# Cross-attention and expert layers: attention written out, its placings and its normalisation moved to ScalarE

## The chip, the cores and the metric

One core of a Trainium2 chip runs the whole program in one launch. The metric is the device time of that launch in microseconds, the median of several runs. The engines named below are TensorE (PE; its weight loads PEld), VectorE (DVE), ScalarE (ACT), GpSimd (POOL) and SyncE (SP, which only issues transfers here).

## What is computed

Two layers, each a cross-attention and an expert network, over x of 4 batches x 1024 tokens x 256, with 77 context rows of 192 per batch. All is float32. `_layernorm` has no scale or bias.

```python
def _L0_xattn_ref(x, context, Wq, Wk, Wv, Wo, bo):      # 8 heads of 64; L1: the same with 16
    q = (x @ Wq).reshape(B, Nq, HEADS, DIM_HEAD)
    k = (context @ Wk).reshape(B, context.shape[1], HEADS, DIM_HEAD)
    v = (context @ Wv).reshape(B, context.shape[1], HEADS, DIM_HEAD)
    sim = jnp.einsum('bihd,bjhd->bhij', q, k) * SCALE
    attn = jax.nn.softmax(sim, axis=-1)
    out = jnp.einsum('bhij,bjhd->bihd', attn, v)
    out = out.reshape(B, Nq, HEADS * DIM_HEAD)
    return out @ Wo + bo
...
x = x + _L0_xattn_ref(_layernorm(x, axis=-1), ctx_768, ...)
x = x + _L0_ffn_ref(_layernorm(x, axis=-1), ...)      # 2 of 8 experts per batch, gelu
x = x + _L1_xattn_ref(_layernorm(x, axis=-1), ctx_768, ...)
x = x + _L1_ffn_ref(_layernorm(x, axis=-1), ...)      # 16 experts choose 64 tokens each
```

## The kernel before

`build` runs four phases one after the other: `attention_phase` for layer 0 (tiles named a0), `ffn0_phase`, `attention_phase` for layer 1 (a1) and `expert_choice_phase`. Only `attention_phase` is touched by the change.

An attention phase works in **passes** of eight token tiles of 128 tokens (NT = 8). A pass takes one batch and one group of eight heads: layer 0 has 8 heads and so 4 passes, layer 1 has 16 heads and so 8 passes, two for each batch. One token tile of a pass is a **step**, counted by k. The softmax over 77 context rows of eight heads is 616 columns wide. The key side is folded ahead of time: g = Wq K^T and v = V Wo, per batch and group, so that a step is scores = xn g, softmax, and probabilities times v. Products that must be exact to float32 are split in a high and a low part (`_hi`, `_lo`, type fp32r), three matmuls for each product. ScalarE writes the high part out of PSUM, VectorE subtracts it for the low part.

The work of step k on each engine, in its order:

- TensorE: a **prep** (two transposes of the normalised tile of step k+2 into `misc_bank`, L468), the **scores** of k (12 matmuls, L490), a **fold** (one of the uses of `misc_bank` that compute g or v for the next pass: `setup`, L270 for K, L278 for V), the transposes of the probabilities of k-2 (L501), and **attend** for k-3 (15 matmuls, L512). The fold matmuls are plain float32, and each is recorded as two pieces. There are four K folds, then three V folds with 6, 8 and 2 pieces, in the first seven steps of a pass. In a step without a prep the fold stands ahead of the scores.
- ScalarE: xT_hi of the prep (L545), g_hi or v_hi of the fold (L285, L288), `probT_copy` of k-2 (four copies, L562 and L563) and exp of k (L554).
- VectorE: statistics of a finished tile (L646, L650; for layer 0's batches 2 and 3 also `bare_stats`, L329, two in each step of the first pass, and `take_mean` in the steps 8 and 9, L335 to L338), **normalise** of k+3 (L600), the residual of k-4 (L641), xT_lo of the prep (L589), the score maximum of k (L607), the sum of k-1 (L626), the low part of the fold (L293, L298), the reciprocal of k-1 and the subtraction of the maximum (L618). At step 4 of a pass it then places K and V for the pass after next (`place_k`, L306, into kdiag, and `place_v`, L314, into vdiag: two copies each of 64 partitions x 308).
- GpSimd: the probabilities of k-1 divided by their sum (L729), pT_lo of k-2 (L735), the output bias added to the tile of k+2 (`add_bo`, L742, with a one-column operation of `wait_apart` ahead of it, L84).

Preps stand in every pass of layer 0, and in the first pass of each batch of layer 1. `misc_bank` is one PSUM bank: each of its uses on TensorE waits (`misc_free`) until VectorE has taken the low part of the use before. The tiles xn, mx, sm, rc and pT have two buffers, ex has four. Ahead of the loop a first block projects K and V and does the folds of the first pass in several banks (`first_bank`); it ends with a barrier of the engines.

In code the passes are taken two at a time: `body(it, first, last)` is two passes. Layer 0 has two bodies, both written out. Layer 1 has four: `bodies_of` writes out the first and the last, and runs the two between as a loop of the engine:

```python
            body(0, first=True, last=bodies == 1)
            if bodies > 3:
                with engine.Fori(1, bodies - 1) as it:
                    body(it, first=False, last=False)
```

Of the kernel before, what the change touches and what calls it, by code (L numbers as in the profile page):

```python
# [100 lines left out]
def attention_phase(pr, name, heads, kT, vT, bo_in, load=None):  # L101
# [14 lines left out]
    bodies = B * groups // 2  # L116
    UB = 2 * NT
    PREPS = NT * (2 // groups)
    AHEAD = 2
    LAG_T, LAG_AV, LAG_RES, LAG_ST, LAG_AG, LAG_FIN = 2, 3, 4, 6, 8, 9  # L120
    STEPS = UB + LAG_FIN + 1
    ROUTER_AT = 12
    PLACE_AT = NT // 2

    def place(it, k):

        shift, kk = divmod(k, UB)
        p, t = divmod(kk, NT)
        return ((it + shift) * 2 + p if groups == 1 else it + shift), p, t

    def prep_due(k):

        return groups == 1 or k % UB < NT

    def prep_count(it, k):
        return it * PREPS + (k if groups == 1 else k // UB * NT + k % UB)

    with ExitStack() as ctx:
# [30 lines left out]
        power = sb("power", [P, NT])  # L169
        if load:  # L170
# [34 lines left out]
        first_bank = [pr.bank[j] for j in (4, 5, 6, 7, 0, 1, 4, 3, 2)]  # L205
        CPB = 4


        V_USES = [(c, min(2, NCH - c)) for c in range(0, NCH, 2)]
# [3 lines left out]
        def uses_of_step(it, k, last):  # L213

            uses = []
            if prep_due(k + AHEAD) and not (last and k + AHEAD >= UB):
                uses.append(("prep", k + AHEAD))
            if k % NT < SETUP and not (last and k >= NT):
                uses.append(("setup", k // NT + 1, k % NT))
            return uses  # L220

        FIRST_USES = [("setup", 0, j) for j in range(SETUP)] + [("prep", k) for k in range(AHEAD)]
        PER_BODY = PREPS + 2 * SETUP

        def numbered(it, last):

            at, out = len(FIRST_USES) + it * PER_BODY, []
            for k in range(UB):
                now = []
                for use in uses_of_step(it, k, last):  # L230
                    now.append((at, use))
                    at = at + 1
                out.append(now)
            return out

        def bodies_of(engine, body):

            body(0, first=True, last=bodies == 1)
            if bodies > 3:
                with engine.Fori(1, bodies - 1) as it:  # L240
                    body(it, first=False, last=False)
            elif bodies == 3:
                body(1, first=False, last=False)
            if bodies > 1:
                body(bodies - 1, first=False, last=True)

        def finishes(k):

            return groups == 1 or k % UB >= NT
# [5 lines left out]
        def pass_of(it, q):  # L255

            b, p, _ = place(it, q * NT)
            return b, p, (0 if groups == 1 else p)

        def first_preps():  # L260
            return [(at, use) for at, use in enumerate(FIRST_USES) if use[0] == "prep"]

        def setup(pe, it, bank, q, j):

            b, p, g = pass_of(it, q)
            if j < 2 * KD:
                kd, half = divmod(j, 2)
                for k in range(GP // 2):
                    pair = half * GP // 2 + k
                    mm = pe.matmul(bank[:, bass.ts(k, 2 * NC)], wqT[:, g * GP + pair, bass.ts(kd, P)],  # L270
                                   kdiag[:, q % 2, pair, :, :].rearrange("p o j -> p (o j)"), start=True, stop=True)
            else:
                c0, m = V_USES[j - 2 * KD]
                for c in range(c0, c0 + m):
# [1535 lines left out]
```

## Time and profile before

| what | value |
|---|---|
| time, median of 3 runs | 1176.93 us (1174.19 to 1177.87) |
| time of the profiled execution | 1174.7 us |
| its span, first to last instruction | 1172.9 us |
| TensorE busy | 1029.4 us, 88% |
| VectorE busy | 770.0 us, 66% |
| ScalarE busy | 447.0 us, 38% |
| GpSimd busy | 503.5 us, 43% |
| granted TensorE clock, mean | 0.946 of full speed |
| first attention, tiles of a0 | about 42 to 236 us |
| second attention, tiles of a1 | about 638 to 995 us |

A busy share is a mean over stages that have different limits, so a stage is read by its windows and by its timeline. In a timeline each line has the start, the length, the engine, the line of the program, the operation with what it writes and reads, and in brackets how long the engine was idle before and what released it. A matmul's length there overlaps with the next one's start. The clock is given as a share of full speed, where 1.00 is 2.4 GHz and 0.50 is 1.2 GHz.

### The profile page before, as it was taken

The page shows a single profiled execution, that of the slowest core. Times are in us where ns is not written, and L with a number is a line of the kernel's source. Part 1 is how long each engine was busy: PE and PEld are TensorE (multiplying, and loading weights), DVE is VectorE, ACT ScalarE, POOL GpSimd, SP SyncE. Part 2 cuts the span into 40 slices and gives each one's busy share as a digit, 9 for nine tenths or more (in the row PEclk, how much of TensorE's full clock was granted, in tenths as well). Part 3 has the DMA queues.
Part 4 walks back from the last instruction along what each step waited for, and adds up shares of the span by engine and source line. Part 5 has one row for each costly group of instructions (what it writes and reads, how often), then busy time and mean ns, then how long its engine had stood idle before and what let it go on. Part 6 is the DMA issues. An engine that isn't in the chain of part 4 may idle for free. (4 is left out here: it accounts for less than half of the span.)

```text
span 1172.9 us, 19032 instructions
## 1 busy us (share of the span) xinstructions
PE 1029.4 (88%) x6668; PEld 928.1 (79%) x6668; DVE 770.0 (66%) x1889; ACT 447.0 (38%) x964; POOL 503.5 (43%) x529
## 2 busy tenths in 40 slices
PE   7878899849999999999998799999999996809993
PEld 5678799726899999999997689989999996307882
DVE  3589888866576666766745678878978875362221
ACT  3344455333443343333321344544545543302220
POOL 2147678785011001002001255755756775016775
PEclk9899999959999999999999899999999999958997
DMA  9000000022202202202200000000000000915884
GB/s 272 2 1 2 1 1 1 1 73 73 73 3 71 73 1 72 72 0 72 73 1 6 0 1 2 1 1 1 0 0 0 1 1 3 349 57 129 218 208 46
DMA packets 49436, 57.53 MB, mean 49 GB/s; under 512 B 5000, under 2 KB 45520, under 8 KB 49360
## 3 DMA queue, kind: packets, MB, share of 16 engines
q1 hardware_dynamic: 43216, 48.15, 12.9%
q0 software_dynamic: 6144, 8.39, 4.2%
q8 instruction: 45, 0.74, 0.3%
q14 instruction: 31, 0.25, 0.1%
HBM read 43.95 MB, written 12.58 MB: 48 GB/s over the span
## 5 line engine op out<-in xcount | busy, mean ns | idle before, releaser
L1092 ACT ACTIVATE f0.hid<-bank,f0.b 128x512 f32<-128x512 f32 x128 | 88.3, 690 | 230.3 <-PE bank L969 227.2
L84 POOL TENSOR_TENSOR wait_carry<-one 128x1 f32<-128x1 f32 x107 | 22.9, 214 | 310.0 <-DVE f0.xn L1158 149.1
L986 PE MATMUL bank<-f0.w_hi,f0.h_hi 128*128 128x256 f32 x512 | 146.0, 285 | 0.0
L986 PE MATMUL bank<-f0.w_hi,f0.h_lo 128*128 128x256 f32 x512 | 142.8, 279 | 0.0
L986 PE MATMUL bank<-f0.w_lo,f0.h_hi 128*128 128x256 f32 x512 | 142.7, 279 | 0.0
L1177 DVE CAST f0.h_hi<-f0.hid 128x512 fp32r<-128x512 f32 x128 | 56.1, 438 | 123.3 <-ACT f0.hid L1092 123.0
L729 POOL TENSOR_TENSOR a1.ex<-a1.ex,a1.rc 128x616 f32<-128x616 f32 x64 | 77.9, 1217 | 121.5 <-DVE a1.rc L632 121.4
L969 PE MATMUL bank<-f0.xT_hi,f0.w_hi 128*128 128x512 f32 x256 | 101.5, 397 | 8.6 <-DVE f0.w_lo L1171 8.6
L735 POOL TENSOR_TENSOR a1.pT_lo<-a1.pT,a1.pT_hi 128x640 fp32r<-128x640 f32 x64 | 101.6, 1588 | 1.5 <-ACT a1.pT L563 1.5
L969 PE MATMUL bank<-f0.xT_hi,f0.w_lo 128*128 128x512 f32 x256 | 101.7, 397 | 0.0
L969 PE MATMUL bank<-f0.xT_lo,f0.w_hi 128*128 128x512 f32 x256 | 101.5, 396 | 0.0
L986 PEld LDWEIGHTS bank<-f0.w_hi,f0.h_hi 128*128 128x128 f32 x512 | 96.2, 188 | 5.4 <-issue 1.1
L986 PEld LDWEIGHTS bank<-f0.w_hi,f0.h_lo 128*128 128x128 f32 x512 | 96.6, 189 | 3.9
L512 PE MATMUL bank<-a1.v_hi,a1.pT_hi 128*128 128x256 f32 x320 | 96.3, 301 | 3.3 <-POOL a1.pT_lo L735 1.9
L986 PEld LDWEIGHTS bank<-f0.w_lo,f0.h_hi 128*128 128x128 f32 x512 | 96.7, 189 | 0.0
L1179 DVE TENSOR_TENSOR f0.h_lo<-f0.hid,f0.h_hi 128x512 fp32r<-128x512 f32 x128 | 90.2, 705 | 4.4
L512 PE MATMUL bank<-a1.v_hi,a1.pT_lo 128*128 128x256 f32 x320 | 90.6, 283 | 0.0
L512 PE MATMUL bank<-a1.v_lo,a1.pT_hi 128*128 128x256 f32 x320 | 90.5, 283 | 0.0
L490 PE MATMUL bank<-a1.g_hi,a1.xT_hi 128*128 128x308 f32 x256 | 84.6, 330 | 0.0
L607 DVE TENSOR_REDUCE a1.mx<-bank 128x4 f32<-128x308 f32 x128 | 55.2, 473 | 37.1 <-PE bank L490 37.0
L490 PE MATMUL bank<-a1.g_hi,a1.xT_lo 128*128 128x308 f32 x256 | 78.3, 306 | 0.0
L490 PE MATMUL bank<-a1.g_lo,a1.xT_hi 128*128 128x308 f32 x256 | 78.2, 306 | 0.0
(231 smaller groups left out, 2915.9 us busy)
## 6 DMA issues: line engine op xcount, KB each, us to landing
stage<-f_w SPq DMA_DIRECT2D x16, 1024.0 KB, 6.2
f1.w<-f_w SPq DMA_DIRECT2D x48, 256.0 KB, 4.2
x_res<-x_in SPq DMA_DIRECT2D x4, 1024.0 KB, 12.5
xn_rows<-f1c.xn SPq DMA_DIRECT2D x4, 1024.0 KB, 5.4
out<-x_res SPq DMA_DIRECT2D x4, 1024.0 KB, 10.9
stage<-a_wqT SPq DMA_DIRECT2D x1, 1024.0 KB, 5.7
stage<-a_wo SPq DMA_DIRECT2D x1, 1024.0 KB, 9.6
a0.w_next<-a_wk SPq DMA_DIRECT2D x1, 768.0 KB, 9.4
```

The source lines that it names most:

```text
L84: ins = engine.tensor_tensor(spare, self.one[:], self.one[:], ALU.mult)
L490: mm = pe.matmul(score_bank[k % 2][half][:, 0:HALF], xt[:, kd, bass.ts(t, P)], gm[:, p, kd, bass.ts(half, HALF)], start=(i == 0), stop=(i ...
L512: mm = pe.matmul(av_bank[:, 0:D], pt[:, k % 2, bass.ts(c, P)], vm[:, p, c, :], start=(i == 0), stop=(i == 3 * NCH - 1))
L607: rd = dve.tensor_reduce(mx[:, k % 2, bass.ts(half, GH // 2)], score_bank[k % 2][half][:, 0:HALF].rearrange("p (h j) -> p h j", h=GH // 2) ...
L729: pool.tensor_tensor(e3, e3, rc[:, k % 2, :].unsqueeze(2).to_broadcast([P, GH, NC]), ALU.mult).then_inc(mul_done, 1)
L735: pool.tensor_tensor(pT_lo[:, k % 2, :], pT[:, k % 2, :], pT_hi[:, k % 2, :].bitcast(F32), ALU.subtract).then_inc(pT_lo_done, 1)
L969: mm = pe.matmul(h_bank[i % 2][:], w1_of(wt, j, kd, f), xt[:, kd, bass.ts(c, CHK)], start=(n == 0), stop=(n == 3 * KD - 1))
L986: mm = pe.matmul(y_of(i, t), ht[:, i % RING, bass.ts(t, P)], w2_of(wt, j, f), start=(f == 0 and n == 0 and t % 2 == 0), stop=(f == FT - 1 ...
L1092: act.activation(hid[:, i % 2, :], h_bank[i % 2][:], ACT.Gelu, bias=b1[:, j, f:f + 1]).then_inc(gelu_done, 1)
L1177: dve.tensor_copy(h_hi[:, i % RING, :], hid[:, i % 2, :]).then_inc(h_hi_done, 1)
L1179: dve.tensor_tensor(h_lo[:, i % RING, :], hid[:, i % 2, :], h_hi[:, i % RING, :].bitcast(F32), ALU.subtract).then_inc(h_lo_done, 1)
```

## The change

- Both attention stages are written out step by step; `body`, `bodies_of` and the loop go, and steps are counted through by u.
- `place_k` and `place_v` go from VectorE to ScalarE inside the passes: K at step 4 and V at step 5, as activations with Copy, behind the normalisation and ahead of exp. The placings of the first two passes stay on VectorE in the first block.
- The normalisation of a token tile goes from VectorE (tensor_scalar, subtract mean, multiply rstd) to ScalarE as one activation with Identity, scale = rstd and bias = -mean * rstd. Its place in ScalarE's order is behind `probT_copy(k-2)`; in step k it is the tile of k+3, as before. A new tile `minus_mr` holds the bias; VectorE computes it for eight tiles at a time (`shift`).
- The V folds are cut anew: chunks (0, 4), (1), (2), (3), so four uses of 4 pieces, and SETUP is 8 in place of 7. `first_bank` has one bank more.
- TensorE's scores wait only for the prep of their own tile, and at the first step of a pass for its K folds; attend waits for the V folds at the first step of a pass. The folds stand behind the scores in all steps.
- `wait_apart` in this phase becomes a plain wait.

```diff
-        V_USES = [(c, min(2, NCH - c)) for c in range(0, NCH, 2)]
+        V_USES = [(0, NCH - 1)] + [(c,) for c in range(1, NCH - 1)]
...
-            def scores(it, k, ready):
...
-                pe.wait_ge(misc_free, ready + 1)
+            def scores(u):
+                n, t = divmod(u, NT)
                 pe.wait_ge(sub_done, u + 1)
+                if prep_due(u):
+                    pe.wait_ge(misc_free, evicted("prep", u))
+                if t == 0:
+                    pe.wait_ge(misc_free, evicted("setup", n, 2 * KD - 1))
...
+            for k in range(U + LAG_AV):
+                if prep_due(k + AHEAD):
+                    prep(misc_bank, k + AHEAD)
+                if k < U:
+                    scores(k)
+                    if ("setup", k // NT + 1, k % NT) in use_at:
+                        fold(k // NT + 1, k % NT)
+                if 0 <= k - LAG_T < U:
+                    probs_transpose(k - LAG_T)
+                if k >= LAG_AV:
+                    attend(k - LAG_AV)
...
         @block.scalar
...
+            def normalise(u):
+
+                b, _, t = place(u)
+                if u % NT == 0:
+                    act.wait_ge(shift_done, b + 1)
+                if u >= 2:
+                    act.wait_ge(misc_written, use_at["prep", u - 2 if u % NT >= 2 or groups == 1 else u - NT - 2] + 1)
+                i = b * NT + t
+                act.activation(xn[:, u % 2, :], pr.x[:, i, :], ACT.Identity, bias=minus_mr[:, i:i + 1],
+                               scale=pr.rstd[:, i:i + 1]).then_inc(xn_ready, 1)
...
+            for k in range(U + LAG_T):
+                if prep_due(k + AHEAD):
+                    prep_hi(misc_bank, k + AHEAD)
+                if ("setup", k // NT + 1, k % NT) in use_at:
+                    fold_hi(k // NT + 1, k % NT)
+                if k >= LAG_T:
+                    probT_copy(k - LAG_T)
+                if prep_due(k + AHEAD + 1):
+                    normalise(k + AHEAD + 1)
+                if k < U and k % NT == PLACE_AT and k // NT + 2 < passes:
+                    for dst, src in k_parts(k // NT + 2):
+                        act.activation(dst, src, ACT.Copy)
+                if k < U and k % NT == PLACE_AT + 1 and k // NT + 2 < passes:
+                    for dst, src in v_parts(k // NT + 2):
+                        ins = act.activation(dst, src, ACT.Copy)
+                    ins.then_inc(vdiag_ready, 1)
+                if k < U:
+                    exp(k)
...
         @block.vector
...
-            def normalise(it, k, at):
-
-                b, _, t = place(it, k)
-                dve.wait_ge(misc_written, at)
-                dve.tensor_scalar(xn[:, k % 2, :], pr.x[:, b * NT + t, :], pr.mean[:, bass.ds(b * NT + t, 1)],
-                                  pr.rstd[:, bass.ds(b * NT + t, 1)], ALU.subtract, ALU.mult).then_inc(xn_ready, 1)
+            def shift(b):
+
+                if b >= LATE:
+                    dve.wait_ge(bare_rstd_done, b - BARE + 1)
+                part = bass.ts(b, NT)
+                dve.scalar_tensor_tensor(out=minus_mr[:, part], in0=pr.mean[:, part], scalar=-1.0, in1=pr.rstd[:, part],
+                                         op0=ALU.mult, op1=ALU.mult).then_inc(shift_done, 1)
...
-                        if k % NT == PLACE_AT and not last:
-                            place_k(dve, it, k // NT + 2)
-                            place_v(dve, it, k // NT + 2).then_inc(vdiag_ready, 1)
...
             def add_bo(u):
...
-                pr.wait_apart(pool, xn_ready, prep_count(it, k) + 1)
+                pool.wait_ge(xn_ready, prep_count(u) + 1)
```

## Rows read from the trace of the kernel before

**Rows 1.** The page, part 1: TensorE's busy time, share and instructions.
```profile
...
PE 1029.4 (88%) x6668; PEld 928.1 (79%) x6668; DVE 770.0 (66%) x1889; ACT 447.0 (38%) x964; POOL 503.5 (43%) x529
...
```

**Rows 2.** Windows by pass: PE, PEld, DVE, ACT, POOL busy; clock, DMA share, GB/s.
```profile
...
48.70:96.70 48.00, 37.33 (x249) 33.82 (x248) 43.54 (x98) 19.58 (x47) 23.80 (x27) 0.95 0.00 1
96.70:146.10 49.40, 42.29 (x304) 40.28 (x304) 43.38 (x122) 22.46 (x55) 32.25 (x35) 0.97 0.00 1
146.10:187.30 41.20, 40.44 (x310) 39.70 (x311) 35.81 (x99) 23.06 (x57) 30.77 (x35) 1.00 0.01 1
...
659.40:701.10 41.70, 35.55 (x250) 33.00 (x249) 33.89 (x80) 20.30 (x46) 22.08 (x23) 0.99 0.00 1
...
740.90:785.50 44.60, 41.73 (x305) 40.55 (x305) 35.65 (x92) 21.98 (x53) 28.56 (x31) 0.96 0.01 1
785.50:824.60 39.10, 38.45 (x291) 37.41 (x290) 32.19 (x77) 20.47 (x49) 24.26 (x20) 1.00 0.00 1
...
908.30:947.80 39.50, 39.40 (x301) 38.64 (x301) 31.70 (x87) 21.60 (x52) 28.17 (x31) 1.00 0.01 2
...
```

**Rows 3.** Timeline, third pass of the second attention: start, length, engine, line [idle, releaser].
```profile
...
763.50 2.44 DVE L306 COPY a1.kdiag<-kT 64x308 f32 x2
...
765.95 1.22 DVE L314 COPY a1.vdiag<-vT 64x308 f32 x2
...
767.92 0.42 DVE L589 TENSOR_TENSOR a1.xT_lo<-bank,a1.xT_hi 128x256 fp32r<-128x256 f32 x1
...
768.40 2.42 PE L278 MATMUL bank<-stage,a1.vdiag 128*128 128x256 f32 x8 [2.77 <-DVE a1.xT_lo L589]
...
```

**Rows 4.** Timeline of VectorE, seventh pass of the second attention: the score maxima.
```profile
...
922.79 0.86 DVE L607 TENSOR_REDUCE a1.mx<-bank 128x4 f32<-128x308 f32 x2 [0.49 <-PE bank L490]
...
927.57 0.86 DVE L607 TENSOR_REDUCE a1.mx<-bank 128x4 f32<-128x308 f32 x2 [0.50 <-PE bank L490]
...
933.11 0.86 DVE L607 TENSOR_REDUCE a1.mx<-bank 128x4 f32<-128x308 f32 x2 [0.60 <-PE bank L490]
...
939.32 0.87 DVE L607 TENSOR_REDUCE a1.mx<-bank 128x4 f32<-128x308 f32 x2 [0.85 <-PE bank L490]
...
```

**Rows 5.** Timeline of one dense step of that pass, TensorE and ScalarE.
```profile
...
917.83 0.69 PE L270 MATMUL bank<-a1.kdiag,stage 128*128 128x154 f32 x4
...
918.35 0.71 PE L501 MATMUL bank<-ident,a1.ex 128*128 128x128 f32 x5
...
919.10 0.60 ACT L562 ACTIVATE a1.pT_hi<-bank 128x512 fp32r<-128x512 f32 x1
...
919.59 0.27 ACT L563 ACTIVATE a1.pT_hi<-bank 128x128 fp32r<-128x128 f32 x1
...
920.23 0.30 ACT L563 ACTIVATE a1.pT<-bank 128x128 f32<-128x128 f32 x1
...
920.69 0.38 PE L468 MATMUL bank<-ident,a1.xn 128*128 128x128 f32 x2
...
920.83 0.39 PE L490 MATMUL bank<-a1.g_hi,a1.xT_hi 128*128 128x308 f32 x1
...
```

**Rows 6.** Groups by line and form, ScalarE: xcount, busy us, mean ns.
```profile
...
L1092 ACT ACTIVATE f0.hid<-bank,f0.b 128x512 f32<-128x512 f32 x128 | 88.3, 690 | 230.3 <-PE bank L969 227.2 <-DVE f0.h_lo L1179 3.1
...
L545 ACT ACTIVATE a1.xT_hi<-bank 128x256 fp32r<-128x256 f32 x32 | 11.8, 370 | 5.0 <-PE bank L468 5.0
...
L554 ACT ACT_TABLE_LOAD x1 | 1.3, 1283 | 0.0
...
```

**Rows 7.** Two lines' instructions: count, ns min/median/max, first and last start.
```profile
...
L600 DVE TENSOR_SCALAR a0.xn<-x_res,mean,rstd x32: 381/400/1659, 42.2 to 204.2; 128x256 f32<-128x256 f32 x32
...
L306 DVE COPY a1.kdiag<-kT x16: 302/825/2049, 639.3 to 891.4; 64x308 f32<-64x308 f32 x8, 64x308 f32 x8
...
```

**Rows 8.** Timeline, first attention, second pass: GpSimd's pT_lo and VectorE's mean copy.
```profile
...
100.05 1.57 POOL L735 TENSOR_TENSOR a0.pT_lo<-a0.pT,a0.pT_hi 128x640 fp32r<-128x640 f32 x1
...
100.11 1.53 DVE L337 COPY mean<-a0.bare_mv 128x8 f32<-128x8 f32 x1
...
```

More of the change, by code:

```diff
@@ L203, in attention_phase, with evicted @@
         av_bank, misc_bank = pr.bank[6], pr.bank[7]
-        first_bank = [pr.bank[j] for j in (4, 5, 6, 7, 0, 1, 4, 3, 2)]
+        first_bank = [pr.bank[j] for j in (4, 5, 6, 7, 0, 1, 4, 5, 3, 2)]
         CPB = 4
-        V_USES = [(c, min(2, NCH - c)) for c in range(0, NCH, 2)]
+        V_USES = [(0, NCH - 1)] + [(c,) for c in range(1, NCH - 1)]
         SETUP = 2 * KD + len(V_USES)
         assert SETUP <= NT
[L213 to L249, printed above, removed]
+        use_at = {}
+        for j in range(SETUP):
+            use_at["setup", 0, j] = len(use_at)
+        for u in range(AHEAD):
+            use_at["prep", u] = len(use_at)
+        for u in range(U):
+            if prep_due(u + AHEAD):
+                use_at["prep", u + AHEAD] = len(use_at)
+            if u % NT < SETUP and u // NT + 1 < passes:
+                use_at["setup", u // NT + 1, u % NT] = len(use_at)
+        def evicted(*use):
+            return use_at[use] + 2
         def vdiag_rows(q, lo, off):
@@ L253, in vdiag_rows, with pass_of, setup @@
             return v[:, :, off:off + NC]
[L255 to L265, printed above, removed]
+        def pass_of(n):
+            return n // groups, n % 2, n % groups
+        def setup(pe, bank, n, j):
+            _, _, g = pass_of(n)
             if j < 2 * KD:
@@ L551, in exp, with prep_hi, fold_hi @@
-            def exp(it, k):
-                u = it * UB + k
+            def prep_hi(bank, u):
+                t = u % NT
+                act.wait_ge(misc_written, use_at["prep", u] + 1)
+                act.activation(xT_hi[:, :, bass.ts(t, P)], bank[:, 0:D].rearrange("p (c t) -> p c t", c=KD),
+                               ACT.Copy).then_inc(misc_hi, 1)
+            def fold_hi(n, j):
+                act.wait_ge(misc_written, use_at["setup", n, j] + 1)
+                setup_hi(act, misc_bank, n, j).then_inc(misc_hi, 1)
@@ L569, in body @@
-            def body(it, first, last):
-                uses = numbered(it, last)
-                for k in range(UB + LAG_T if last else UB):
-                    if k < UB:
-                        for at, use in uses[k]:
-                            misc(it, at, use)
-                    if k >= LAG_T or not first:
-                        probT_copy(it, k - LAG_T)
-                    if k < UB:
-                        exp(it, k)
-            bodies_of(act, body)
+            for u in range(AHEAD):
+                normalise(u)
@@ new lines, in _ @@
+            for u in range(AHEAD):
+                prep_hi(first_bank[SETUP + u], u)
+            normalise(AHEAD)
+            for k in range(U + LAG_T):
[13 more added lines that the diff above has]
+                        ins = act.activation(dst, src, ACT.Copy)
+                    ins.then_inc(vdiag_ready, 1)
+                if k < U:
+                    exp(k)
```

386 lines of the change are left out of this document (170 added, 216 removed).

## The prediction, made before the changed kernel was timed

> **What bounds the kernel now.** The page comes first: TensorE is busy 88% of the span [rows 1], so time is gained only where it waits. The windows by pass (eight token tiles each) say where. Two passes of the second attention do the same work, the third and the seventh: 44.6 us against 39.5, with 41.73 and 39.40 us of TensorE busy and a granted clock of 0.96 and 1.00. In the first attention the first two passes take 48.0 and 49.4 us, the third 41.2 [rows 2]. What the longer ones have and the others don't is the placing of kdiag and vdiag for the pass after next (`place_k`, `place_v`, at step 4 of a pass).
>
> The timeline around one placing shows the wait: two kdiag copies from 763.50 to 765.94, two vdiag copies to 767.17, then VectorE's backlog, down to the xT_lo subtraction that ends at 768.34. TensorE's next fold starts at 768.40, with 2.77 us idle ahead of it, since `misc_bank` must be read out first [rows 3]. A fold at the same place of the seventh pass has no such wait.
>
> Apart from these waits the step is TensorE's own. Score maxima follow each other by 4.77 us in a step with a K fold and a prep, by 5.54 us where the fold is 6 pieces of V, by 6.21 us where there are 8 + 2 pieces and no prep [rows 4]. A K fold takes 0.52 us (917.83 to 918.35 [rows 5]); so a V piece is (5.54 - 4.77 + 0.52)/6 = 0.215, and a prep 4.77 - 0.52 + 10 x 0.215 - 6.21 = 0.19; I take 0.21.
>
> **The change, part by part.**
> (a) *Placings leave VectorE.* On VectorE a kdiag copy took 302 ns at best and 2049 at worst [rows 7] and waits for GpSimd in the long cases, as the mean copy in [rows 8] does. All of it goes. They end in TensorE's wait: the third pass of the second attention loses 44.6 - 39.5 = 5.1 us by it: the wait, and folds at the lower clock behind it (eight V matmuls took 2.42 us [rows 3], at the steady step's 0.215 they take 1.7). Five passes with preps have such a placing (two of the first attention, three of the second). In passes without preps the same edit is worth 1 to 2 us, as nothing waits for misc_bank ahead of the scores.
> (b) *Normalising leaves VectorE.* In the first attention this instruction takes 400 ns in the median and up to 1659 [rows 7]. Where VectorE is the slower engine (the first attention's first pass, with two bare_stats a step, and the two steps with take_mean) this is time on the path.
> (c) *take_mean stays.* Its copy of 128x8 took 1.53 us, from 100.11 to 101.64, and GpSimd's pT_lo ended at 101.62 [rows 8]. The steps around it are VectorE's: 6.46 and 6.43 us between maxima, which start at 96.72, 103.18 and 109.61; each loses its normalising (about 0.5 us), one gets a `shift` (bounds: 0.16 us, as the small tensor_scalar there, and 0.47, as the g_lo one); 5.95 and 6.1.
> (d) *Normalising on ScalarE is a new link in TensorE's path.* This is where my sum differs from "the stalls go". ScalarE's order in step k is prep_hi(k+2), fold_hi, probT_copy(k-2), normalise(k+3), exp(k); TensorE opens step k+1 with prep(k+3). On VectorE the normalising was done a step earlier. Now the ring is: scores, fold, transposes, four copies on ScalarE, normalise, prep, scores. From the steady step [rows 5]: the transposes end at 918.35 + 0.71 = 919.06, the copies start at 919.10, the last of them starts at 920.23 and lasts 0.30. ScalarE's instructions overlap by 0.11 (919.70 against 919.59), so normalise starts at 920.42. Its length: a 256-column copy takes 370 ns; a bias operand made 512 columns 690 instead of 600, so 90 ns for each of two operands: 0.55 [rows 5, 6]. It ends at 920.97, and TensorE starts 0.06 later as at 768.40 [rows 3], or twice that: at 921.03 to 921.09. The prep's first matmul starts at 920.69 now. Late by 0.34 to 0.40, and the weights' load is no longer hidden; I take **0.40 us a step**. Bounds: 0.18 if the operands cost nothing (0.37 long), 0.60 if they also keep it from overlapping the copy ahead.
> The Trainium skill (ScalarE: Activation LUTs, "What ACT_TABLE_LOAD costs") speaks against this move: it gives each pointer operand 93 ns and an ACTIVATE without them 186 ns + 0.833 ns a column. By it the instruction is an estimated 585 ns, and the sum would be about 2 us less favourable. The rows' 90 ns agree.
> It is paid in each step k from 2 on that is followed by a prep: 27 of the first attention, less two that VectorE sets, and 3 + 9 + 15 = 27 of the second: 52 x 0.40 = 20.8 us.
> (e) *The place copies on ScalarE* come behind the normalising, ahead of exp(k). Bounds: 0.30 us each as on VectorE, 0.43 as 308 columns out of PSUM. Two delay exp by up to 0.8 us, and behind exp are prep_hi, VectorE's xT_lo, TensorE's fold. In a V step exp would start, from the scores' end, after fold 0.9, transposes 0.5, copies 1.4, normalise 0.5 and two place copies 0.7, at 4.0 us, and the chain takes 1.4 more: 5.4, just inside the 5.5 of that step. I take 0; uncovered it is 0.3 in each of 8 steps.
> (f) *V folds in four uses of 4 pieces instead of 6, 8, 2*: the same 16 pieces. One more fold_hi and lo a pass hide under TensorE. scores no longer waits for all evictions: in dense steps that wait had already ended, so 0.
> (g) *Loops written out*: only the second attention's third to sixth pass looped. The fourth takes 39.1 us with TensorE busy 38.45 [rows 2], which leaves a loop nothing to cost: 0; bounds -0.6 (all of that) and +1 us a pass, for fetching the instructions.
> (h) *wait_apart gone*: GpSimd, busy 28.17 of 39.5 us even in a dense pass [rows 2], loses 0.2 us a step: 0; 0.2 us at each end of a stage.
> (i) *Start of each stage*: one more setup use (0.3 to 0.5 us), shift ahead of the first normalise and a hop to ScalarE (0.4). With (h): +1.1 together.
>
> **The sum by passes.** A K step with prep becomes 4.77 + 0.40 = 5.17; a V step with prep 4.77 - 0.52 + 0.86 + 0.40 = 5.51; without prep 4.56 and 4.90. First attention: first pass, two start steps of 4.3 as now (no transposes yet, so no ring), one of 5.5 (the first copies come late to it), one of 5.17, four of 5.51 = 41.3 against 48.0; second, 5.95 + 6.1 + 5.2 + 5.17 + 22.0 = 44.4 against 49.4; third, 42.8 against 41.2; fourth, without folds, +0.5. Together -9.6. Second attention: first pass, 4.3 + 4.3 + 5.5 + 5.17 + 5.51 + 3 x 4.90 = 39.5 against 41.7; third and fifth (alike to 0.1 us), 4 x 5.17 + 5.51 + 14.7 = 40.9 against 44.6 each; seventh, which has no placing to win, 40.9 against 39.5; the second, fourth and sixth, 4 x 4.56 + 4.90 + 3 x 5.51 = 39.7 against 39.1 to 39.8. Together -7.2. With +1.1 the change gives -15.7 us: 1174.7 (the profiled execution, 1.8 over its span) becomes 1159.0. The median of the runs is 2.2 above that execution; I take 1.5 of it: **1160.5 us**.
>
> **Rivals.** *The ring is slack.* If the normalising costs ScalarE little, only the gains stay: with 0.18 a step 1149 us, with none 1140. For it: ScalarE is busy only 21.60 of 39.5 us [rows 2]. Against: between the last copy's end (920.53) and the prep's matmul (920.69) there are 0.16 us [rows 5]. 0.20.
> *The ring is dearer, or the place copies show.* 0.60 a step and 0.3 in 8 steps: 12.8 more, 1173. For it: every prep stands behind four copies, so whatever ScalarE is late by is paid in full. Against: the durations of its instructions hardly scatter. 0.14, part of which reaches "no difference".
> *On the other side: the table.* If Identity is not in the set that exp uses, each normalise loads a table, 1283 ns [rows 6], and exp loads its own again. The ring grows by 1.28: 52 x 1.28 = 67 us, 1227 us. It decides from 36.5/52 = 0.70 us of wait a step, that is a normalise of 0.86 us with what precedes it. Against: copies and exp alternate here with one load in the stage. 0.04; another 0.04 for a wait beyond 0.70 of other origin.
> The Trainium skill (ScalarE: Activation LUTs, "Table sets: the hidden batching unit") says that cheap functions, identity among them, are in every set; by it this rival is out. No row here shows Identity.
> *The change does not do what it says*: the waits at the placings persist because something else on VectorE is late there (the stats, the remaining mean copy). Then (a) is worth half: 1169 us. Against: the backlog in [rows 3] is the copies alone. 0.06.
>
> **Numbers.** Forecast 0.52, slack ring 0.20, dear ring 0.14, persisting waits 0.06, table or other long waits 0.08. The range reaches from between the slack cases to the dear one: 1145 to 1172. A measurement of this kernel tells 0.3% (3.5 us) from no change; faster by more 0.87, within 0.05, slower 0.08.
>
> **What would show it.** Score maxima 5.1 to 5.2 us apart in K steps with a prep, 4.55 in those without; L-rows of the normalising at 0.55 to 0.6 us on ScalarE, and TensorE's prep waiting for them about 0.4 us some fifty times (no wait: the ring is slack). No gap of 3 us ahead of a V fold, clock 1.00 in these passes; take_mean's two gaps still there, near 1 us. The third pass of the second attention near 41 us, the seventh slower than before. A table load ahead of each normalise, or exp late enough that the fold waits for xT_lo, would prove me wrong.

## The result, and the profile after

The changed kernel takes 1166.37 us in the median (1162.18 to 1171.38), the kernel before 1176.93: a ratio of 0.9924 with a 95% interval of [0.9903, 0.9946], faster by 0.76%. (The ratio is estimated from all runs; the two medians alone give 0.9910.) The forecast was 1160.5. The profiled execution of after took 1164.6 us against 1174.7, so 10.1 us went where 15.7 were forecast, and the two executions are compared from here on. The page's first part shows what moved: VectorE lost 52 us of work (770.0 in [rows 1]), ScalarE took on 44.

```profile
...
PE 1028.9 (88%) x6668; PEld 921.5 (79%) x6668; DVE 717.7 (62%) x1809; ACT 491.3 (42%) x1072; POOL 489.9 (42%) x457
...
```

The windows by pass: the first three of the first attention, then the first, third, fourth and seventh of the second, to be laid beside [rows 2]. Columns as there.

```profile
...
49.60:91.70 42.10, 36.25 (x251) 32.96 (x251) 33.14 (x87) 25.03 (x60) 22.51 (x20) 0.99 0.00 1
91.70:137.40 45.70, 42.37 (x306) 39.15 (x306) 36.65 (x112) 27.71 (x68) 30.69 (x27) 1.00 0.00 1
137.40:180.60 43.20, 41.50 (x307) 39.26 (x306) 32.03 (x90) 25.98 (x64) 29.07 (x26) 1.00 0.01 2
...
653.00:693.30 40.30, 34.92 (x245) 32.32 (x245) 28.37 (x72) 24.06 (x55) 21.12 (x18) 0.98 0.01 1
733.80:775.40 41.60, 40.45 (x300) 38.55 (x299) 30.22 (x84) 25.47 (x62) 26.09 (x22) 1.00 0.01 2
775.40:815.60 40.20, 39.42 (x296) 37.95 (x295) 28.12 (x71) 24.25 (x58) 24.91 (x19) 1.00 0.00 1
897.40:938.60 41.20, 40.15 (x300) 38.52 (x300) 30.11 (x83) 23.75 (x58) 26.06 (x22) 1.00 0.00 1
...
```

Both signs show at once. The passes that had a placing are shorter (49.4 to 45.7, 44.6 to 41.6) and their granted clock rose from 0.96 or 0.97 to 1.00; the passes without one (third of the first attention, seventh of the second) are longer, 41.2 to 43.2 and 39.5 to 41.2. From the score maxima, the passes of the first attention took 42.15, 45.73 and 43.16 us (48.0, 49.4 and 41.1 before), the seven of the second 40.4, 40.5, 41.6, 40.2, 41.6, 40.2 and 41.2 (41.7, 39.8, 44.6, 39.1, 44.5, 39.2 and 39.5). The first attention ends 6.3 us earlier and the second gives 3.1; all the rest of the program together gives 0.7.

VectorE's timeline gives the steps of the third pass of the second attention, as [rows 4] did for a dense pass before.

```profile
...
739.04 0.86 DVE L599 TENSOR_REDUCE a1.mx<-bank 128x4 f32<-128x308 f32 x2 [0.88 <-PE bank L473]
...
744.26 0.86 DVE L599 TENSOR_REDUCE a1.mx<-bank 128x4 f32<-128x308 f32 x2 [0.88 <-PE bank L473]
...
749.50 0.86 DVE L599 TENSOR_REDUCE a1.mx<-bank 128x4 f32<-128x308 f32 x2 [0.88 <-PE bank L473]
...
754.72 0.86 DVE L599 TENSOR_REDUCE a1.mx<-bank 128x4 f32<-128x308 f32 x2 [0.88 <-PE bank L473]
...
760.28 0.86 DVE L599 TENSOR_REDUCE a1.mx<-bank 128x4 f32<-128x308 f32 x2
...
765.57 0.86 DVE L599 TENSOR_REDUCE a1.mx<-bank 128x4 f32<-128x308 f32 x2 [1.29 <-PE bank L473]
...
770.49 0.86 DVE L599 TENSOR_REDUCE a1.mx<-bank 128x4 f32<-128x308 f32 x2 [1.30 <-PE bank L473]
...
```

Steps with a K fold and a prep are 5.22 to 5.24 us (4.77 before), the V step with a prep is 5.56, the V step without one 4.92. Between them stands one of 5.29: it follows the kdiag placing, and without it would be 4.91.

Why 5.23: the timeline of one such step of the seventh pass, to be laid beside [rows 5].

```profile
...
903.73 0.60 ACT L547 ACTIVATE a1.pT_hi<-bank 128x512 fp32r<-128x512 f32 x1
...
904.85 0.30 ACT L548 ACTIVATE a1.pT<-bank 128x128 f32<-128x128 f32 x1
...
905.01 0.62 ACT L535 ACTIVATE a1.xn<-x_res,a1.minus_mr,rstd 128x256 f32<-128x256 f32 x1
...
905.68 0.20 PEld L452 LDWEIGHTS bank<-ident,a1.xn 128*128 128x128 f32 x2 [0.41 <-ACT a1.xn L535]
905.68 0.44 PE L452 MATMUL bank<-ident,a1.xn 128*128 128x128 f32 x2 [0.21 <-ACT a1.xn L535]
...
```

The normalising starts 0.14 us before the last copy ends, lasts 0.62, and TensorE starts the prep 0.05 later. TensorE shows two idle times ahead of it: 0.41 of the weight load, 0.21 of the matmul. The second alone would undercount: the step is longer by 0.46. The summary of line L535 (its row for the second attention) says how often. Its last row counts both attentions: 64 loads of weights waited for it, 41.4 us together, with those at the starts of the stages among them.

```profile
...
L535 ACT ACTIVATE a1.xn<-x_res,a1.minus_mr,rstd x32: 584/620/622, 646.4 to 921.0; 128x256 f32<-128x256 f32 x32
...
  PEld bank L452: 41.4, 64
...
```

### The profile page after: what moved, and what is told of

The parts are those of the page before. It is cut to its first block and busy times, and to the rows that moved or that the text cites. A ratio compares the mean times of both kernels' runs of the same rounds, so it can differ in the third digit from the quotient of the medians.

```text
span 1162.8 us, 18574 instructions
## 1 busy us (share of the span) xinstructions
PE 1028.9 (88%) x6668; PEld 921.5 (79%) x6668; DVE 717.7 (62%) x1809; ACT 491.3 (42%) x1072; POOL 489.9 (42%) x457
## 5 line engine op out<-in xcount | busy, mean ns | idle before, releaser
L84 POOL TENSOR_TENSOR wait_carry<-one 128x1 f32<-128x1 f32 x35 | 7.9, 225 | 272.5 <-DVE f0.xn L1127 149.1
L473 PE MATMUL bank<-a1.g_hi,a1.xT_hi 128*128 128x308 f32 x256 | 81.9, 320 | 0.0
```

The source lines that it names most:

```text
L473: mm = pe.matmul(score_bank[u % 2][half][:, 0:HALF], xt[:, kd, bass.ts(t, P)], gm[:, n % 2, kd, bass.ts(half, HALF)], start=(i == 0), stop ...
```

## The experiments

Each row is an edit of the changed kernel. They were timed in four groups, each beside runs of the kernel before: after alone (median of before 1176.93 us); norm_early, norm_place_early, norm_dve and place_dve (1175.77); norm_twice, norm_imm, early_again and mean_reduce (1175.60); both_reduce and place_early (1174.23). Between groups a difference of 2 to 3 us says nothing by itself.

| kernel | median us (range) | ratio to before |
|---|---|---|
| after | 1166.37 (1162.18 to 1171.38) | 0.9924 [0.9903, 0.9946] |
| norm_early | 1142.22 (1139.07 to 1142.68) | 0.9702 [0.9652, 0.9752] |
| norm_place_early | 1136.81 (1135.28 to 1138.94) | 0.9664 [0.9614, 0.9714] |
| norm_dve | 1149.18 (1146.03 to 1150.45) | 0.9763 [0.9712, 0.9814] |
| place_dve | 1181.10 (1178.78 to 1185.28) | 1.0038 [1.0007, 1.0068] |
| norm_twice | 1195.16 (1194.17 to 1196.14) | 1.0152 [1.0096, 1.0208] |
| norm_imm | 1159.08 (1158.10 to 1160.06) | 0.9846 [0.9791, 0.9900] |
| place_early | 1163.64 (1162.70 to 1165.49) | 0.9920 [0.9885, 0.9955] |
| early_again | 1138.40 (1135.68 to 1139.96) | 0.9664 [0.9620, 0.9707] |
| mean_reduce | 1138.39 (1135.61 to 1139.78) | 0.9666 [0.9622, 0.9710] |
| both_reduce | 1136.87 (1133.82 to 1137.28) | 0.9679 [0.9637, 0.9721] |

### The ring: the same instruction, ahead of the copies

The edit moves the normalising on ScalarE from behind `probT_copy` to directly behind `prep_hi`, ahead of the fold's and the transposes' copies. Engine, instruction and waits stay.

```diff
                     prep_hi(misc_bank, k + AHEAD)
+                if prep_due(k + AHEAD + 1):
+                    normalise(k + AHEAD + 1)
                 if ("setup", k // NT + 1, k % NT) in use_at:
                     fold_hi(k // NT + 1, k % NT)
                 if k >= LAG_T:
                     probT_copy(k - LAG_T)
-                if prep_due(k + AHEAD + 1):
-                    normalise(k + AHEAD + 1)
```

> The changed kernel with the normalisation kept on ScalarE but put directly behind prep_hi(k+2), ahead of fold_hi, in place of behind the four copies. Theory (the ring): TensorE's prep waits in each step because the normalisation starts only behind the copies out of the transposes; ahead of them ScalarE is idle some 1.5 us, so the wait goes. K steps with a prep fall from 5.23 to 4.77 us, V steps from 5.57 to 5.11, the gap of 0.49 us ahead of the prep disappears, 52 x 0.46 = 24 us less, some of it given back where VectorE sets the step (first two passes of the first attention): about 1144 us against 1166. The 0.4 us of the place copies stay. Rival (ScalarE is simply loaded too much, wherever the work stands): the steps stay at 5.2 us, as xT_hi, the copies or exp become late by the same 0.5 us; 1162 to 1168 us.

1142.22 us, 24 less than after. Timeline of norm_early, seventh pass of the second attention, ScalarE, the prep and two score maxima:

```profile
...
887.16 0.86 DVE L599 TENSOR_REDUCE a1.mx<-bank 128x4 f32<-128x308 f32 x2 [0.49 <-PE bank L473]
...
889.36 0.30 ACT L548 ACTIVATE a1.pT<-bank 128x128 f32<-128x128 f32 x1
...
889.72 0.24 PEld L452 LDWEIGHTS bank<-ident,a1.xn 128*128 128x128 f32 x2
889.82 0.38 PE L452 MATMUL bank<-ident,a1.xn 128*128 128x128 f32 x2
...
889.98 0.72 ACT L540 ACTIVATE a1.ex<-a1.ex 128x616 f32<-128x616 f32 x1 [0.33 <-DVE a1.ex L609]
...
890.61 0.36 ACT L520 ACTIVATE a1.xT_hi<-bank 128x256 fp32r<-128x256 f32 x1
...
890.87 0.59 ACT L535 ACTIVATE a1.xn<-x_res,a1.minus_mr,rstd 128x256 f32<-128x256 f32 x1
...
891.93 0.86 DVE L599 TENSOR_REDUCE a1.mx<-bank 128x4 f32<-128x308 f32 x2 [0.49 <-PE bank L473]
...
```

The prep's matmul and its load have no idle time ahead of them, and the maxima are 4.77 us apart, as before the change. The normalising sits in time in which ScalarE had nothing else: from 891.46 to 892.45 it waits for the fold. So the 0.46 us a step is the instruction's place in the queue, not the engine's load. The seventh pass takes 38.9 us, 0.5 less than before the change, of which 0.4 in its four V steps (5.11 + 4.91 + 4.91 + 4.89 against 5.54 + 6.21 + 4.05 + 4.41); 5.11 is 4.77 - 0.52 + 0.86, the forecast's step without the ring. All that the changed kernel loses in this pass is the ring.

### Dose and price of the ring

Two more kernels change only the length of that instruction. The first runs it twice, the second replaces it by a plain copy (so the token tiles are not normalised).

```diff
...
+                act.activation(spare[:, u % 2, :], pr.x[:, i, :], ACT.Identity, bias=minus_mr[:, i:i + 1],
+                               scale=pr.rstd[:, i:i + 1])
                 act.activation(xn[:, u % 2, :], pr.x[:, i, :], ACT.Identity, bias=minus_mr[:, i:i + 1],
...
```

```diff
-                act.activation(xn[:, u % 2, :], pr.x[:, i, :], ACT.Identity, bias=minus_mr[:, i:i + 1],
-                               scale=pr.rstd[:, i:i + 1]).then_inc(xn_ready, 1)
+                act.activation(xn[:, u % 2, :], pr.x[:, i, :], ACT.Copy).then_inc(xn_ready, 1)
```

> The changed kernel with the normalising activation done twice in its place behind the copies (the first result goes to a spare tile and is not used). Theory (the ring is closed, every ns on it is paid): it lasts 0.62 us and overlaps the next by 0.12, so K steps with a prep go from 5.23 to 5.73 us, V steps from 5.57 to 6.07, steps without prep stay at 4.57 and 4.90; some 50 x 0.50 = 25 us more, about 1191 us. Rival (0.46 us a step comes from somewhere else in the step, and ScalarE has room): steps stay near 5.23 to 5.4.

> The changed kernel with the normalising activation replaced at its place by a plain copy of the token tile (Copy, no bias or scale operand): the tokens are not normalised, everything else is done. Theory: two operands cost 0.09 us each, so it lasts 0.62 - 0.19 = 0.43 us; the ring step is 5.04 us, 50 x 0.19 = 9.5 us less, 1157 us. Rival (the operands cost nothing, length is by the 256 columns and by where they are read): 0.62 us again, 5.23 a step.

Maxima in K steps of norm_twice (VectorE's timeline, seventh pass of the second attention), and the summary of the tile xn in norm_imm:

```profile
...
935.87 0.86 DVE L602 TENSOR_REDUCE a1.mx<-bank 128x4 f32<-128x308 f32 x2 [0.88 <-PE bank L474]
...
941.59 0.86 DVE L602 TENSOR_REDUCE a1.mx<-bank 128x4 f32<-128x308 f32 x2 [0.88 <-PE bank L474]
...
```

```profile
...
L535 ACT ACTIVATE a1.xn<-x_res x32: 401/439/441, 645.1 to 915.5; 128x256 f32<-128x256 f32 x32
...
```

| length of the normalising, us | K step with prep | V step with prep | K, V step without |
|---|---|---|---|
| 0.44 (norm_imm) | 5.05 | 5.38 | 4.57, 4.90 |
| 0.62 (after) | 5.23 | 5.57 | 4.57, 4.90 |
| 0.62 + 0.50 (norm_twice) | 5.72 | 6.05 | 4.57, 4.90 |

Every 0.18 us of the instruction is 0.18 us of the step, and steps without a prep don't feel it. The steps behind a placing rise by the same 0.49, from 5.93 to 5.96 up to 6.43 to 6.45. norm_twice is 28.8 us over after (1195.16; I expected about 1191). The slope is as expected, and some 3 us more stand at the starts of the two attentions: the first attention's third and fourth intervals are 6.85 and 6.53 us in place of 5.60 and 5.22, the second attention's second 5.94 in place of 4.25. The first two rows also price the operands: 0.62 - 0.44 = 0.18 us for two, if Copy and Identity are alike otherwise, which was not tested apart. norm_imm takes 1159.08 us where 1157 was expected: its steps are as expected, and its two attentions start with an interval of 5.87 and 5.74 us (4.07 and 4.62 in after), as other kernels here do now and then. The Trainium skill (ScalarE: Activation LUTs, "What ACT_TABLE_LOAD costs") gives 93 ns for a pointer operand; this trace agrees with 90.

### One half of the change at a time

```diff
-            def normalise(u):
...
+                dve.tensor_scalar(xn[:, u % 2, :], pr.x[:, i, :], pr.mean[:, i:i + 1],
+                                  pr.rstd[:, i:i + 1], ALU.subtract, ALU.mult).then_inc(xn_ready, 1)
```

> The changed kernel with the normalisation back on VectorE (tensor_scalar with mean and rstd at its old place, no shift), the placings still on ScalarE. Theory: the placings are the whole gain and the normalisation on ScalarE is a loss of 24 us, against 3 to 5 us won on VectorE in the first attention's first two passes; K steps at 4.77 us; about 1147 us. Rival (the normalisation's move is what keeps VectorE in time): the first attention's first two passes go back to 5.3 to 6.4 us a step and eat the gain; 1158 us or more.

```diff
-                    for dst, src in k_parts(k // NT + 2):
-                        act.activation(dst, src, ACT.Copy)
...
+                if k < U and k % NT == PLACE_AT and k // NT + 2 < passes:
+                    for dst, src in k_parts(k // NT + 2) + v_parts(k // NT + 2):
+                        ins = dve.tensor_copy(dst, src)
+                    ins.then_inc(vdiag_ready, 1)
```

> The changed kernel with the place copies back on VectorE, K and V together at step 4 of a pass, the normalisation on ScalarE. Theory (the gain is the wait of a fold behind the placings): gaps of 2.5 to 3 us ahead of a V fold come back in five passes with preps, with the clock at 0.5 for a while, and smaller ones in three others; 5 x 5.1 + 3 x 1 = 28 us less 4 us for ScalarE's copies: about 1190 us, slower than the kernel before. Rival (with VectorE relieved of the normalisation and the ring's slack the placings hide): 1168 us.

In norm_dve of the two only the placings leave VectorE, and `shift` goes, as nothing needs it. It takes 1149.18 us, 17.2 less than the whole change; K steps are 4.77. In place_dve only the normalising leaves; it takes 1181.10, 0.4% slower than before the change (interval 0.1% to 0.7%). So what pays is norm_dve's part, 2.4% of the time or 27 us, and the normalising, put on ScalarE beside it, gives more than half of it back. Not all of the 27 us is the placings: both kernels keep the change's smaller parts (V folds cut anew, loops written out, fewer waits). The second attention's seventh pass, which has no placing, takes 38.9 us in norm_dve against 39.5 before; at 0.5 us a pass that is some 5 of the 27, an estimate from this one pass. On VectorE the normalising is as long as before; the summary of its tile in norm_dve, first attention, has the figures of [rows 7] again:

```profile
...
L580 DVE TENSOR_SCALAR a0.xn<-x_res,mean,rstd x32: 381/402/1669, 41.8 to 192.8; 128x256 f32<-128x256 f32 x32
...
```

What that costs is seen against norm_early, which has it on ScalarE in the better place: 43.0, 44.2 and 40.5 us for the first attention's three passes against 39.1, 43.0 and 39.5, and 39.6 against 38.1 for the second attention's first. Its other six passes are alike to 0.05 us. The 1.5 us of that first pass stand all in its first interval (5.76 against 4.26), one of those that vary from execution to execution, so only the first attention's part is shown: 6 us, of which 0.9 stand in its first three intervals.

In place_dve the old wait is back. Timeline of the third pass of the second attention, beside [rows 3]:

```profile
...
768.76 2.42 DVE L684 COPY a1.kdiag<-kT 64x308 f32<-64x308 f32 x2
...
771.20 1.08 DVE L684 COPY a1.vdiag<-vT 64x308 f32<-64x308 f32 x2
...
773.04 0.42 DVE L574 TENSOR_TENSOR a1.xT_lo<-bank,a1.xT_hi 128x256 fp32r<-128x256 f32 x1
...
773.51 0.88 PE L254 MATMUL bank<-stage,a1.vdiag 128*128 128x256 f32 x2 [2.16 <-DVE a1.xT_lo L574]
...
```

The same chain of copies, backlog, xT_lo and fold as in [rows 3]; the wait is 2.16 us rather than 2.77, and the granted clock of that pass is 0.96 again. I had expected 1190 us and it was 1181.1. By the passes, a placing costs 4.05 us in the third one (45.25 us against 41.20 in the seventh) where 5.1 was taken, and in a pass without preps, where 1 was taken, 0.1 against after (40.33 against 40.23). That TensorE, late by the ring already, waits less for VectorE would explain the first, and is not shown.

### The place copies

```diff
                     prep_hi(misc_bank, k + AHEAD)
-                if ("setup", k // NT + 1, k % NT) in use_at:
-                    fold_hi(k // NT + 1, k % NT)
-                if k >= LAG_T:
-                    probT_copy(k - LAG_T)
                 if prep_due(k + AHEAD + 1):
                     normalise(k + AHEAD + 1)
...
                     ins.then_inc(vdiag_ready, 1)
+                if ("setup", k // NT + 1, k % NT) in use_at:
+                    fold_hi(k // NT + 1, k % NT)
+                if k >= LAG_T:
+                    probT_copy(k - LAG_T)
                 if k < U:
                     exp(k)
```

> As the kernel with the early normalisation, and the place copies too stand there (behind the normalisation, ahead of fold_hi) in place of ahead of exp. Theory (place copies hold up exp, and with it xT_hi, xT_lo and the next fold): the intervals behind the two place steps, 5.94 and 5.96 us in the changed kernel (5.30 in passes without preps behind them), lose 0.4 us each; 4 us less in all, about 1140 us, and no wait of a fold for xT_lo there. Rival (the copies cost the same wherever they stand, now by delaying fold_hi and the copies of the probabilities): no difference to the early normalisation alone, 1144 us.

1136.81 us: 5.4 under norm_early, 30 under after and 39 under before, the best of the kernels tried. In the changed kernel the chain at a kdiag placing was this (its timeline, third pass of the second attention):

```profile
...
757.41 0.62 ACT L535 ACTIVATE a1.xn<-x_res,a1.minus_mr,rstd 128x256 f32<-128x256 f32 x1
...
757.90 0.93 ACT L567 ACTIVATE a1.kdiag<-kT 64x308 f32<-64x308 f32 x2
...
758.85 0.72 ACT L540 ACTIVATE a1.ex<-a1.ex 128x616 f32<-128x616 f32 x1
...
759.48 0.36 ACT L520 ACTIVATE a1.xT_hi<-bank 128x256 fp32r<-128x256 f32 x1
...
759.87 0.42 DVE L581 TENSOR_TENSOR a1.xT_lo<-bank,a1.xT_hi 128x256 fp32r<-128x256 f32 x1 [1.41 <-ACT a1.xT_hi L520]
...
760.35 0.73 PEld L254 LDWEIGHTS bank<-stage,a1.vdiag 128*128 128x128 f32 x4 [0.36 <-DVE a1.xT_lo L581]
...
```

ScalarE goes through it without a gap, and the fold at its end waits. Ten intervals of the two attentions (two in each of the first attention's first two passes, one in each of the second's first six) are longer than their kind by 0.37 to 0.40 us, and in each the weight load of the fold waits 0.36 to 0.40 us for xT_lo. In norm_place_early the same intervals are 5.11 and 4.91, with no wait. In its timeline the copies stand in a hole of ScalarE's:

```profile
...
735.10 0.92 ACT L563 ACTIVATE a1.kdiag<-kT 64x308 f32<-64x308 f32 x2
...
736.53 0.60 ACT L269 ACTIVATE a1.v_hi<-bank 128x512 fp32r<-128x512 f32 x1 [0.52 <-PE bank L254]
...
```

Behind the copies ScalarE still waits 0.52 us for TensorE's fold. The windows of norm_place_early, third and seventh pass of the second attention:

```profile
...
716.60:755.50 38.90, 38.90 (x300) 38.28 (x299) 30.11 (x83) 25.36 (x61) 26.39 (x23) 1.00 0.01 2
871.40:910.30 38.90, 38.90 (x300) 38.28 (x299) 30.12 (x84) 23.68 (x57) 26.38 (x23) 1.00 0.00 1
...
```

By its records TensorE is busy for all of it: in these passes no wait is left for another order to win.

The place copies alone ahead of the fold's copies, with the normalising left behind them:

> The changed kernel with only the place copies moved ahead of fold_hi, the normalisation left behind the four copies. Theory: the ring stays (5.23 and 5.57 us), the intervals of 5.94, 5.93 and 5.96 fall to 5.57 and those of 5.30 to 4.91; 10 such intervals by 0.38 = 4 us less, 1162 us. Rival (with the ring in place the copies' delay was hidden in it or is given back elsewhere): no difference, 1166.

1163.64 us, where 1162 was expected. The medians are 2.7 us apart, but the ratio to before is 0.9920, and 0.9924 for after, so the time shows no difference. The steps do. The delay behind the placings goes (in the second attention 5.29 becomes 4.91, 5.96 becomes 5.55), but the step with the copies in it grows by 0.15, from 5.57 to 5.71 and from 5.54 to 5.69. Timeline of place_early in that step, third pass of the second attention:

```profile
...
757.27 0.30 ACT L548 ACTIVATE a1.pT<-bank 128x128 f32<-128x128 f32 x1
757.59 0.60 ACT L535 ACTIVATE a1.xn<-x_res,a1.minus_mr,rstd 128x256 f32<-128x256 f32 x1
...
758.25 0.44 PE L452 MATMUL bank<-ident,a1.xn 128*128 128x128 f32 x2 [0.36 <-ACT a1.xn L535]
...
```

The placing itself delays nothing there: the fold's copy starts at 755.60, after 755.58. But the normalising starts 0.32 us behind the last copy's start and not 0.16 as behind these copies in the other steps, and does so in each of the ten placing steps; why is open. The net is 0.24 us a placing. With the normalising out of the ring the same copies cost nothing.

### What is left: the two steps with take_mean

norm_place_early still has 5.95 us in both steps of the first attention's second pass around take_mean. Three kernels look at them: the same kernel again (early_again), take_mean's copy as a reduction over one element (mean_reduce), and also its `+ EPS` as a reduction over two, with a third column of bare_mv set to EPS (both_reduce). The main lines of both_reduce's edit:

```diff
...
-            dve.tensor_copy(pr.mean[:, bass.ts(b, NT)], bare_mv[:, b, :, 0])
-            dve.tensor_scalar(bare_ve[:, b, :], bare_mv[:, b, :, 1], EPS, None, ALU.add).then_inc(bare_ve_done, 1)
+            dve.tensor_reduce(pr.mean[:, bass.ts(b, NT)], bare_mv[:, b, :, 0:1], AX_X, ALU.max)
+            dve.tensor_reduce(bare_ve[:, b, :], bare_mv[:, b, :, 1:3], AX_X, ALU.add).then_inc(bare_ve_done, 1)
...
```

> The kernel with normalisation and place copies both early, once more as the base of the next: 1137 us, K steps 4.77.

> The kernel with normalisation and place copies early, and take_mean's copy of 128x8 on VectorE (1.53 us) written as a tensor_reduce over an axis of one element, which gives the same numbers. Theory (this copy waits for GpSimd's operation as the kdiag copies did, a reduction does not): it takes 0.2 us, the two steps of the first attention at 5.95 us fall to about 4.9, with the gaps of 1.65 and 1.21 us ahead of their K folds gone or below 0.4; 2 us less, about 1135. Rival (the length is the copy's own, by its layout with a stride of two): 1.5 us again, no difference.

> The kernel with both moves early and the mean copy as a reduction, and now the operation behind it too (variance plus epsilon, 128x8) written as a tensor_reduce over two elements, the second a stored epsilon. In the run before, the copy fell to 0.16 us and the addition behind it rose from 0.16 to 1.46 us. Theory (the wait for GpSimd goes to the next operation of a kind that waits; reductions don't): both 0.16 us, the steps of 5.88 and 5.87 us fall to 4.8 to 5.2, 1.5 to 2 us less, about 1136.5 us. Rival (a fixed delay behind the statistics, whatever reads them): some operation there again takes 1.3 us more, same steps.

VectorE's timeline of mean_reduce at that place, with GpSimd's row from the same stretch ahead of it:

```profile
...
93.07 1.57 POOL L709 TENSOR_TENSOR a0.pT_lo<-a0.pT,a0.pT_hi 128x640 fp32r<-128x640 f32 x1
...
93.13 0.16 DVE L313 TENSOR_REDUCE mean<-a0.bare_mv 128x8 f32<-128x8 f32 x1
93.21 1.46 DVE L314 TENSOR_SCALAR a0.bare_ve<-a0.bare_mv 128x8 f32<-128x8 f32 x1
...
```

And of both_reduce, VectorE:

```profile
...
93.05 0.16 DVE L313 TENSOR_REDUCE mean<-a0.bare_mv 128x8 f32<-128x8 f32 x1
93.13 0.16 DVE L314 TENSOR_REDUCE a0.bare_ve<-a0.bare_mv 128x8 f32<-128x16 f32 x1
...
97.15 0.91 DVE L594 SCALAR_TENSOR_TENSOR a0.minus_mr<-mean,rstd 128x8 f32<-128x8 f32 x1
...
```

mean_reduce missed its aim (1138.39 us against 1138.40 for early_again, timed beside it): the copy fell from 1.5 to 0.16 us, and the tensor_scalar behind it, 0.16 before, now took 1.46, to 94.67, where GpSimd's instruction ends at 94.64. The wait only passed to the next instruction of the kind that has it. With both replaced it is gone, and the steps fall from 5.95, 5.94 and 5.23 in early_again to 4.77, 5.40 and 5.23 us; the 5.40 is above the 4.8 to 5.2 expected, and `shift` takes 0.91 in it. That is 1.7 us by the steps, and the time doesn't resolve it: 1136.87 us and a ratio to before of 0.9679, against 1138.40 and 0.9664 for early_again in another group.

## Why the forecast was right in its mechanism, and where it missed

The main mechanism held: the placings' waits went and the ring took more than half of the gain back, and neither the table nor the persisting waits came. The time was 5.9 us above the forecast, inside the range, about half of the way to the rival of the dear ring (1173). Half of that rival is what happened: the ring cost 0.46 us a step and not 0.60, but the place copies showed. With them came a sign that the prediction itself had named as proof against it, exp so late that a fold waits for xT_lo, ten times. So the forecast was right about the ring and wrong about the place copies. Pass by pass:

| pass | forecast, us | measured |
|---|---|---|
| first attention, first three | 41.3, 44.4, 42.8 | 42.15, 45.73, 43.16 |
| second, first | 39.5 | 40.4 |
| second, third and fifth | 40.9 | 41.6 |
| second, seventh | 40.9 | 41.2 |
| second, second, fourth and sixth | 39.7 | 40.5, 40.2, 40.2 |

**(d), the ring, was the right mechanism with its term too small.** Forecast 0.40 us a step, measured 0.46: 5.23 against 5.17, 5.57 against 5.51, and in the steps without a prep 4.57 and 4.90 against 4.56 and 4.90. At 52 steps that is 3.1 us. What was too small is the instruction's length, 0.55 from a 256-column copy of 0.37 plus two operands of 0.09. It took 0.62. The operands did cost 0.09 each; the base did not hold: the copies it was taken from read PSUM and write fp32r, and the plain copy of this tile, from SBUF to SBUF in f32, took 0.44 in its place (norm_imm). Which of these differences does it was not tested. The rest of the chain was met: it starts 0.14 us before the last copy ends (taken: 0.11), and TensorE follows 0.05 later (taken: 0.06). norm_early shows that it is the order: with nothing else changed the step is 4.77 again. The estimate of 585 ns from the Trainium skill (ScalarE: Activation LUTs, "What ACT_TABLE_LOAD costs") was nearer to the 620 in the trace than mine.

**(e), the place copies, was the term that failed.** I took 0 and gave 0.3 in each of 8 steps as the price if uncovered. The estimate had exp start at 4.0 us of a 5.5 us step and the chain behind it take 1.4: a margin of 0.1, less than what the sum could carry. The two kdiag copies take 0.93 together (0.7 was put in, and 0.46 each lies above the upper bound of 0.43) and the normalising 0.62 (0.5 was put in); that is 0.35 later, and the margin was gone. Measured are ten intervals of 0.37 to 0.40 us, 3.9 in all: in the first attention one behind each pair of copies, in the second one behind one of the two pairs of a pass. norm_place_early removes them.

These two make 7.0 us, more than the shortfall of 5.6; the remaining terms together came out 1.4 better than taken, and were not taken apart.

**(a), the placings, held.** Behind a placing the fold waits 0.36 to 0.40 us where it waited 2.77, and the granted clock in those passes is 0.98 to 1.00. place_dve brings the wait back with the copies, and norm_dve, with the smaller parts in it, shows the gain: 0.9763. **The rival of persisting waits** falls with both. Its price of 1169 us does not follow from the prediction's own figures: half of 5 x 5.1 us and of 1 to 2 us in three more passes is 14 to 16 us, so about 1175.

**(b) and (c) held**: the steps around take_mean are 5.94 and 5.94 against 5.95 and 6.1, and the weight loads of their folds wait 1.16 and 0.71 us for xT_lo. That `shift` (0.16 to 0.67 us in after) didn't lengthen the second is luck. The mean copy of the first of the two steps took 1.52 us, from 95.11, beside GpSimd's pT_lo from 95.04; that of the second took 0.93, from 101.63, beside a pT_lo from 100.97. It came later, behind `shift`, and waited less by as much. norm_dve against norm_early puts (b) at 5 to 6 us in the first attention; in the second it is not shown.

**(f), (g)**: steps without a prep are as forecast, so folds in four equal parts and the written-out loops cost nothing that shows. They were not undone one by one. **(h) and (i)** were not measured apart; one of the first three intervals of a stage varies by up to 1.5 us, even between two executions of one kernel (the first of the first attention took 4.16 us in norm_place_early and 5.72 in early_again), and what sets that stays open.

**The table did not come.** After has one load on the line of exp in the whole run, as [rows 6] show for before, and L535 has none in its 64 uses; Identity and exp share a table here, as the Trainium skill (ScalarE: Activation LUTs, "Table sets: the hidden batching unit") says of the cheap functions.

**The slack ring** had a fifth of the chances, on ScalarE's 55% of busy time. Its busy share rose to 58 to 61% of a pass, and still TensorE waited in each of these steps. What it describes is norm_early, the same load in another order.

## What to carry to other kernels

When work moves to an engine that is half idle, ask where in its queue it stands and not how much room the engine has: this instruction cost 0.46 us a step behind four copies that wait for TensorE, and nothing two places earlier, in the hole before them. Put what is ready early (its inputs are a step old) ahead of what must wait, and put nothing between the wait and what the bounding engine waits for next. A change of two halves is worth running in halves: here one, with the smaller parts, gave 27 us and the other took 17 of them back.

## What the runs showed of the hardware

The long waits of small VectorE instructions beside GpSimd go by the form of the instruction. Beside a GpSimd tensor_tensor a copy of 128x8 took 1.5 us and a tensor_scalar of the same size took 1.46 where the copy was no longer ahead of it; as tensor_reduce both took 0.16; a scalar_tensor_tensor with both inputs in SBUF took 0.91 (0.16 at best), from 97.15 to 98.06, while a GpSimd instruction ran to 98.03. The Trainium skill (SBUF — State Buffer, "Who interferes with whom") says that copy and tensor_scalar can take the port pair that VectorE shares with GpSimd, that tensor_reduce on this chip does not, and that an instruction with two inputs in SBUF contends with a GpSimd instruction that reads it; the traces agree in all three. I had not expected that curing one instruction would pass the whole wait to the next.

Also new: the same 256-column activation was recorded with 0.62 us where it started 0.16 us behind the start of the copy ahead, and with 0.59 to 0.60 where it started later: behind prep_hi (L535 in norm_early: 590 ns in the median), and behind the same copies in the ten placing steps of place_early. In the same way the plain copy of norm_imm took 0.44 us behind the copies and 0.41 elsewhere, where a 256-column copy out of PSUM to fp32r took 0.37 [rows 6].
